# Storing the edge network's columns of a block in two pieces, on two signals, in the log-sum-exp layers

### Which function is being tuned?

```python
def scatter_logsumexp(src, index, n):
    max_val = segment_max(src, index)
    sum_exp = segment_sum(exp(src - max_val[index]), index)
    return max_val + log(maximum(sum_exp, 1e-30))      # 0 where a node has no edge

def _L0_gnn_ref(x, edge_src, edge_dst, ...):           # 6250 nodes, 200000 edges, 64 features
    h = x @ W_in.T + b_in
    for i in range(3):
        agg = scatter_logsumexp(h[edge_src], edge_dst, N)
        h_new = concatenate([h, agg], -1) @ W_l[i].T + b_l[i]
        h = 0.5 * h + 0.5 * relu(layer_norm(h_new, gamma_l[i], beta_l[i]))
    return h

# in the third network, for every edge:
wk = relu(edge_features @ k_w1 + k_b1) @ k_w2 + k_b2   # 64 -> 64 -> 128
wv = relu(edge_features @ v_w1 + v_b1) @ v_w2 + v_b2
```

### What does the change do?

Each block's columns of `net_out` are stored in two DMAs: columns 0 to 7 once the first four pairs are in the tile, and the rest at the end of the block. The first store counts on a new signal, `net_half_kept`, and the wait ahead of the first pair is now for that signal; the wait for `net_kept`, the store of the rest, moves ahead of the fifth pair.

```diff
--- before.py
+++ after.py
@@ -99,6 +99,7 @@
         net_done = signal("net_product_done")
         net_out_ready = signal("net_out_ready")
         net_kept = signal("net_out_stored")
+        net_half_kept = signal("net_out_first_half_stored")
         hot = signal("one_hots_ready")
         digit = signal("digits_ready")
         counted = signal("one_hots_counted")
@@ -141,7 +142,7 @@
         table = dram("table", [NP, D])
         table_q = dram("table_q", [NP, O])
         edge_net = dram("edge_net", [EP, 2 * O])
-        spare_net = dram("spare_net", [P, 1])
+        spare_net = dram("spare_net", [2, P, 1])
         table_a = dram("table_a", [NP, D + 2])
         record128 = dram("record128", [EP, 2 * D])
         record64 = dram("record64", [EP, D])
@@ -1049,7 +1050,8 @@
                         for k in range(2):
                             for m, sig in enumerate((net_relu, net_out_ready)):
                                 s.activation(primes[:, 2 * k + m:2 * k + m + 1], holder[:, 0:1], ACT.Copy).then_inc(sig.sem, 1)
-                        s.dma_start(spare_net[:, :], holder[:, 0:1]).then_inc(net_kept.sem, 16)
+                        s.dma_start(spare_net[0], holder[:, 0:1]).then_inc(net_kept.sem, 16)
+                        s.dma_start(spare_net[1], holder[:, 0:1]).then_inc(net_half_kept.sem, 16)
                         if l > 0:
                             by_pe.prime_landed(s)
 
@@ -1076,11 +1078,11 @@
                                     s.activation(top, rec[b][:, :, which], ACT.Copy).then_inc(copied.sem, 1)
                                     if l > 0 and k == 0:
                                         relu(i, b, 0)
-                                        s.wait_ge(net_kept.sem, i * 32 + (net_kept.base + 16 * (b + 1)))
+                                        s.wait_ge(net_half_kept.sem, i * 32 + (net_half_kept.base + 16 * (b + 1)))
                                         out_of_net(i, b, 0)
                                 if l == 0:
                                     relu(i, b, 0)
-                                    s.wait_ge(net_kept.sem, i * 32 + (net_kept.base + 16 * (b + 1)))
+                                    s.wait_ge(net_half_kept.sem, i * 32 + (net_half_kept.base + 16 * (b + 1)))
                                     out_of_net(i, b, 0)
                                 for g in range(1, first_out):
                                     out_of_net(i, b, g)
@@ -1089,12 +1091,17 @@
                                     s.activation(fall, fall, ACT.Exp)
                                     s.activation(got[b][:, :, which], got[b][:, :, which], ACT.Exp).then_inc(risen.sem, 1)
                                 for g in range(first_out, n_pairs):
+                                    if g == 4:
+                                        s.wait_ge(net_out_ready.sem, pair(i, b, 3) + net_out_ready.base)
+                                        s.dma_start(edges(edge_net)[:, bass.ds((i * 2 + b) * T + c0, 8), :], net_out[:, 0:8, :]).then_inc(net_half_kept.sem, 16)
+                                        s.wait_ge(net_kept.sem, i * 32 + (net_kept.base + 16 * (b + 1)))
                                     out_of_net(i, b, g)
                                 s.wait_ge(net_out_ready.sem, pair(i, b, n_pairs - 1) + net_out_ready.base)
-                                s.dma_start(edges(edge_net)[:, bass.ds((i * 2 + b) * T + c0, n_net), :], net_out[:, :, :]).then_inc(net_kept.sem, 16)
+                                s.dma_start(edges(edge_net)[:, bass.ds((i * 2 + b) * T + (c0 + 8), n_net - 8), :], net_out[:, 8:n_net, :]).then_inc(net_kept.sem, 16)
                                 if l > 0:
                                     by_pe.land(s, i, b, got[b], done[b])
                         s.wait_ge(net_kept.sem, net_kept.base + 16 * (2 * PAIRS + 1))
+                        s.wait_ge(net_half_kept.sem, net_half_kept.base + 16 * (2 * PAIRS + 1))
 
                     @block.sync
                     def _(sp):
@@ -1142,6 +1149,7 @@
                     sig.base += 2 + 2 * PAIRS * n_pairs
                 net_here.base += 16 * (2 * PAIRS + 1)
                 net_kept.base += 16 * (2 * PAIRS + 1)
+                net_half_kept.base += 16 * (2 * PAIRS + 1)
 
         def logsumexp_layers():
             with ExitStack() as st:
```

### What did one profiled run look like?

How to read it: one execution, slowest core, us unless ns; L and a number is a source line. 1 busy time by engine, 2 the same in 40 slices (tenths; PEclk the granted TensorE clock), 3 DMA queues, 4 the chain that set the end, 5 groups by cost and what they waited for, 6 DMA issues and landing times. The chain is left out here.

```text
span 18416.3 us, 235102 instructions
## 1 busy us (share of the span) xinstructions
PE 14178.5 (77%) x73830; PEld 8940.0 (49%) x74342; DVE 13122.6 (71%) x36985; ACT 2254.3 (12%) x3950; POOL 12868.4 (70%) x13673
## 2 busy tenths in 40 slices
PE   4555457774777759996898898893999689977997
PEld 2323333332333335555777777772555445544554
DVE  6777668886888856665887888785666566655666
ACT  2222222232333310001000000001000000000000
POOL 5777567774777657774777777774777577757776
PEclk7555567776777778887999999996888788877887
DMA  3333333332333322225999999992222222222222
GB/s 95 122 120 114 112 93 129 120 132 85 134 122 131 132 63 68 68 68 135 236 239 247 237 241 238 241 243 74 70 70 70 54 66 70 70 58 62 70 70 66
DMA packets 784180, 2225.90 MB, mean 121 GB/s; under 512 B 326562, under 2 KB 339788, under 8 KB 731388
## 3 DMA queue, kind: packets, MB, share of 16 engines
q1 hardware_dynamic: 213708, 1049.46, 17.0%
q10 hardware_dynamic: 140336, 670.41, 13.6%
q0 software_dynamic: 429504, 498.34, 12.8%
HBM read 1347.69 MB, written 869.48 MB: 120 GB/s over the span
## 5 line engine op out<-in xcount | busy, mean ns | idle before, releaser
L794 POOL DMA_INDIRECT got<-table,index x5784 | 5531.2, 956 | 1747.8 <-issue 1742.7
L655 PE MATMUL banks<-hot,parts 128*128 128x512 bf16 x18816 | 4446.7, 399 | 540.7 <-DVE kept_half L682 500.4
L794 POOL DMA_INDIRECT got<-table_a,index x3960 | 3745.7, 946 | 1192.0 <-issue 1191.2
L655 PEld LDWEIGHTS banks<-hot,parts 128*128 128x128 bf16 x19200 | 1971.7, 103 | 3004.1 <-DVE kept_half L682 563.3
L1670 PE MATMUL banks<-c_w,zt 64*128 64x256 f32 x28224 | 3350.3, 390 | 93.2 <-DVE logit L1728 48.8
L1670 PEld LDWEIGHTS banks<-c_w,zt 64*128 64x128 f32 x28224 | 2738.6, 192 | 509.9 <-DVE logit L1728 91.2
L794 POOL DMA_INDIRECT xg<-table,index x1568 | 1482.3, 945 | 543.0 <-issue 477.6
L794 POOL DMA_INDIRECT qg<-table_q,index x1568 | 1488.3, 949 | 477.8 <-issue 471.7
L881 PE MATMUL banks<-ea,w 64*128 64x256 f32 (+1 forms) x1600 | 810.1, 600 | 1205.3 <-ACT hid L1060 1177.6
L668 PE MATMUL banks<-fold,kept_half 128*128 128x64 f32 x8192 | 1423.4, 355 | 70.5 <-ACT got L690 70.5
L668 PEld LDWEIGHTS banks<-fold,kept_half 128*128 128x128 f32 x8192 | 1378.7, 267 | 107.1 <-ACT got L690 91.7
(11 more groups left out here) (380 smaller groups left out, 13609.2 us busy)
## 6 DMA issues: line engine op xcount, KB each, us to landing
hc<-in_edge ACTq DMA_DIRECT2D x1576, 288.0 KB
record<-rec SPq DMA_DIRECT2D x96, 3136.0 KB, 14.8
wg<-edge_net SPq DMA_DIRECT2D x392, 512.0 KB
record<-rec SPq DMA_DIRECT2D x96, 1617.0 KB, 5.7
edge_net<-net_out ACTq DMA_DIRECT2D x64, 2048.0 KB
record<-rec SPq DMA_DIRECT2D x29, 4032.0 KB, 18.8
got<-table,index POOLq DMA_INDIRECT x5784
edge_net<-net_out ACTq DMA_DIRECT2D x32, 2176.0 KB
```

The lines of the kernel that those rows point to most:

```text
L655: last = nc.tensor.matmul(bank[w][:, :], self.parts[:, k, j:j + 2, :].rearrange("p j f -> p (j f)"), self.hot[g][:, u, :], start=u == 0 an ...
L794: nc.gpsimd.indirect_dma_start(where[:, t, :], None, source, bass.IndirectOffsetOnAxis(ap=index[:, t:t + 1], axis=0)).then_inc(filled, 16)
```

### What were the times without the change?

| what | before |
|---|---|
| time, median of 3 (range) | 18418.71 us (18405.22 to 18433.04) |
| profiled execution: its time, its span | 18418.14 us, 18416.3 us |
| granted TensorE clock, mean | 0.787 |
| PE, DVE, ACT, POOL busy | 77%, 71%, 12%, 70% |
| ACT idle until the store of `net_out` had landed | 206.8 us in 46 waits, all between 2200 and 6500 us; longest 6.4 us |
| of these: layer 1, layer 2 | 15 waits of 1.96 to 3.17 us; 31 waits of 2.45 to 6.40 us |
| DVE idle until a gather had landed (`index`), 2200 to 6500 us | 212.3 us in 22 waits |
| POOL idle until DVE had finished a block, 2200 to 6500 us | 175.8 us in 45 waits |

### What did the forecast say?

GpSimd's 45 gathers (56.2 us a block) and late gathers were taken to limit layer 2; of 56 us gross from its exposed store waits about a third, 18 us, was kept, giving 18400 us, range 18358 to 18432.

### What happened to the run time?

Change in run time: -0.35%.

The changed kernel takes 18354.08 us (median of 7 runs, 18336.42 to 18370.34) against 18414.94 us of the kernel before in the same comparison: ratio 0.9965, 95% interval 0.9955 to 0.9974, so 0.35% or 61 us faster. (The kernel before has two medians, 18418.71 us of the first three runs and 18414.94 us of all seven.)

A forecast was written before the change was run, and what follows sets the result against it.

The forecast's parts named there:

- A wait costs only what sticks out: In layer 2, ScalarE's store wait costs its length less about 3.5 us: 56 us gross; in layer 1 nothing.
- The added issue costs nothing: ScalarE's added store issue, 0.34 us a block, falls where ScalarE idles for TensorE.
- How much reaches the end: Layer 2 falls partly into layer 1's pattern of late gathers and keeps about a third: 18 us.
- Layer 0 stays: Layer 0 is set by its 49 gathers and does not change.

### Why the prediction had the direction and the source right, and the size wrong

**Main cause of the 61 us.** In layer 2, with 17 edge-network columns a block, ScalarE waited 4.6 to 6.4 us behind its first relu for the previous block's store of `net_out` in 30 of 32 blocks, and its second copy of maxima, on which VectorE waits, came 5.9 to 7.7 us after that relu, 6.7 us in the mean, where 4.80 us is enough. With two pieces on two signals that stretch is 4.80 us in every block. VectorE's block shrank from 59.75 to 58.00 us, 51 us over 29 blocks (4678.68 to 6411.57 us before, 4658.36 to 6340.30 after). With the store split in layer 2 alone the kernel took 18375.19 us, 54 us less than the kernel before in the same comparison.

**A wait costs only what sticks out: right.** The prediction priced a store wait at its length less 3.5 us, because TensorE's first product has to end anyway, and got 1.8 us a block in layer 2 and nothing in layer 1. In the trace the stretch from relu to copy lost 1.9 us a block in layer 2, and in layer 1 it was never over 4.81 us, with waits of 2 to 3 us in it or without. The sharpest proof is the kernel that issued both pieces at the end of the block: ScalarE still waited 1.8 to 3.6 us for the first piece in 30 of 32 blocks, and layer 2 ran at 58.02 us a block all the same.

**The added issue costs nothing: nearly right.** A block has one more issue of 0.34 us on ScalarE. Of the 1.9 us that the stretch lost, 1.76 us a block reached VectorE's blocks, so the issue and everything else cost 0.15 us a block at most.

**How much reaches the end: wrong, and this is the step that failed.** A gather is late when VectorE has ended its block and waits 4 to 10 us for the last rows that GpSimd gathered. The prediction took 59.72 us a block of layer 1 (59.48 over the layer's last 28 blocks) as what layer 2 would come near once its wait was gone, since both gather 45 columns with GpSimd, and let two thirds of 56 us go back into late gathers. None went back: layer 2 kept about nine tenths, 1.76 us a block, with not one gather wait over 1 us behind its second block. Layer 1 was the wrong model. With 16 columns a block has eight pairs; SyncE's load of edge features leaves as the block ends and the record store right behind it. Where GpSimd has not paused, both come ahead of its last gather (3026.23 and 3026.91 us, with the last gather's issue ending near 3027.6), and that gather lands 7.5 us after its issue. The prediction blamed the record store alone, and put its start behind the last gather; with the record store of layer 1 cut from 3136 to 448 KB, 14 of 28 blocks were still late, by 5.6 us in the mean, while with the load cut as well, from 512 to 64 KB, the layer ran at 57.17 us a block. With 17 columns the ninth pair's hidden product holds the load back, and the record store behind it in SyncE's order, to about 5 us after the end of the block (4951.94 and 4952.68 for an end at 4947.2 in the changed kernel). Moving one column from layer 2 to layer 1 swapped the two layers: 57.99 us a block in layer 1, 59.28 us in layer 2. Holding the load and the store back in layer 1 by waiting for the last product took the late gathers away with eight pairs too: 57.69 us a block and 18318.06 us in all. In layer 2 there is a second protection, the 1.2 to 2.0 us by which GpSimd is done ahead of VectorE: with the record store issued at the very end of the block, layer 2 still ran at 58.03 us. Layer 1 has blocks before which GpSimd had paused too, 1.31 us in one of them; there load and record store both left at the block's start and no gather was late. In the eight profiles with transfers of full size, VectorE waited 4.4 to 9.7 us wherever the load was issued 0.77 us or more ahead of the end of GpSimd's gathers (58 of 448 block starts), and never over 2.15 us elsewhere.

The Trainium skill, DMA: Bandwidth & Descriptors, section Queues, rings and completion order, says that each DMA engine takes turns between the queues it has work for, a packet at a time. No run here shows the turns themselves; what the runs show would fit: with both of SyncE's transfers of layer 1 cut (512 KB to 64 KB and 3136 KB to 448 KB) its waits for late gathers, 7.4 us in the mean, fell to at most 2.3 us in all but two blocks.

**Layer 0 stays: wrong by 9 us, and by 6 us more behind it.** The prediction put this term at nothing because layer 0 is set by its 49 gathers, and left out that the gathers could feel the store. Without these 15 us the time would have lain inside the forecast range. Its block went from 62.49 to 62.21 us, and the mean gather from 969 to 964 ns, 49 x 5 ns = 0.25 us. The stretch behind layer 0 shrank by 6.3 us. Both were undone when layers 0 and 1 stored in one piece again (62.59 us a block, 316.9 us behind the layer), and both stayed when the two pieces left together at the end of the block (62.29 us, 312.5 us; the other profiles with two pieces there have 62.18 to 62.29 and 309.8 to 314.1 us). So the split itself does it and not the earlier start; by what way two DMAs of 1024 KB disturb gathers less than one of 2048 KB is open.

### What carries over to other kernels?

A wait that is shown ahead of an instruction costs only what is left after the work of other engines that the next step needs as well; measure the stretch from the last common instruction to the one that others wait for, with the wait and without. Before a neighbouring stage is taken as the model of what a shortened stage will come to, compare when their transfers are issued, not only how much work their engines have: here eight and nine column pairs meant loads at the end of the block or nearly 5 us behind it. And where the last gathers of a block decide when the next one starts, hold large loads and stores back until they have landed: in layer 1 one wait on a later signal was worth another 36 us here (18354.08 to 18318.06 us, medians of two comparisons; 45 us when each is set against the kernel before in its own comparison).

### What was not expected of the hardware?

- A gather issued right behind a 512 KB load and a 3136 KB store on another queue was seen landed 7.5 us after the end of its issue, against 1.7 us with both behind it; with the store cut to 448 KB and the load kept, VectorE's waits for such gathers averaged 5.6 us.
- GpSimd's issue of a gather is stretched while VectorE runs segmented scans whose operands all lie in SBUF: 0.94 us alone, and also beside scans that read PSUM; 1.56 us beside four scans of 0.24 us, 2.41 us beside eight. Work given to VectorE to make room for GpSimd lengthened GpSimd's block nearly as much. The Trainium skill, SBUF — State Buffer, section SBUF: two separate sides, describes a port pair that VectorE and GpSimd take exclusively, for a whole instruction, and names VectorE operations with two SBUF inputs among those that take it against a GpSimd operation that reads SBUF. The two durations here agree in who holds up whom; the gather was held through the whole row of scans, some 0.6 and 1.5 us, and not through one scan of 0.24 us.
